# Moving the squared sums of T to pass six, and splitting the final normalisation over DVE, ScalarE and PE

## The diff under test

Three edits.

1. Pass five's partB loses its two instructions on T^2. Pass six's partA gets three in their place: T is put together again from its two halves in `HS[1]`, squared with the outdegree, and added to `acc[:, 1, :]`. `nA[6]` goes from 5 to 8, `nB[5]` from 3 to 1.

2. The variance of h. The blocks are cut into four chunks `CK` of 16, 15, 12 and 6. DVE centres chunk by chunk, ScalarE squares each chunk, PE multiplies the squares by a matrix of ones and accumulates them in one PSUM bank (`psV`, up to four blocks side by side, 512 columns), and DVE folds the four with one reduce. The wide square and reduce on DVE are gone. While ScalarE and PE do this, DVE forms 2x + bias in place in `X`, so that two wide instructions per chunk are left after the variance instead of three.

3. The end. For each chunk DVE scales, adds, and takes the statistics; ScalarE takes the roots of the chunk and then normalises the blocks below MID = 46 with one Identity activation each, whose scale and bias are per-partition operands (`RST`, `NMB`); `norms` on DVE makes these two for chunk c-1 after the wide instructions of chunk c. Blocks 46 to 48 are normalised by DVE. SP writes the output in four chunks and the last partial block, each as its chunk is ready.

```diff
--- before.py
+++ after.py
@@ -220,6 +220,9 @@
         MVT = E1[:, 10000:10000 + NB * 2].rearrange("p (b f) -> p b f", b=NB)
         SDT = E1[:, 10200:10200 + NB]
         RST = E1[:, 10300:10300 + NB]
+        NMB = E1[:, 10400:10400 + NB]
+        CK = ((0, 16), (16, 31), (31, 43), (43, NB))
+        MID = 46
 
         banks = ctx.enter_context(nc.psum_tensor("banks", [P, 8, 512], f32))
         ps = [banks[:, i, :] for i in range(8)]
@@ -231,6 +234,7 @@
         TOP4 = F[:, 5 * 4 * P:8 * 4 * P].rearrange("p (u k f) -> p u k f", u=3, k=4)
         psT4, psL4 = (ps[2], ps[5]), (ps[3], ps[6])
         psT, psL, psS = ps[2], ps[3], ps[4]
+        psV = ps[6]
         psZ = (banks[:, 0:2, 0:2 * EDG], banks[:, 2:4, 0:2 * EDG])
         psH = ps[4:6]
 
@@ -334,7 +338,11 @@
         nsd_ready = sem("nsd_ready")
         lvar_ready = sem("lvar_ready")
         lsd_ready = sem("lsd_ready")
+        centered = sem("centered")
+        squared = sem("squared")
+        norm_made = sem("norm_made")
         y_ready = sem("y_ready")
+        y_rest = sem("y_rest")
         out_done = sem("out_done")
 
         block = ctx.enter_context(nc.Block())
@@ -492,11 +500,15 @@
                         sp.wait_ge(w_copied, j * MU + (h + 1))
                         sp.dma_start(P4[:, h], rows_d[:, ds(t + 4 * h, 4), :]).then_inc(p_in[h], 16)
 
+            for lo, hi in CK:
+                sp.wait_ge(y_ready, min(hi, MID))
+                if hi == NB:
+                    sp.wait_ge(y_rest, 1)
+                full = min(hi, NB - 1)
+                sp.dma_start(out[lo * P:full * P, :].rearrange("(b p) f -> p b f", p=P), T[:, lo:full, 0:P]).then_inc(out_done, 16)
             nl = (NB - 1) * P
-            sp.wait_ge(y_ready, NB)
-            sp.dma_start(out[0:nl, :].rearrange("(b p) f -> p b f", p=P), T[:, 0:NB - 1, 0:P]).then_inc(out_done, 16)
             sp.dma_start(out[nl:N, :], T[0:LASTN, NB - 1, 0:P]).then_inc(out_done, 16)
-            sp.wait_ge(out_done, 32)
+            sp.wait_ge(out_done, 16 * (len(CK) + 1))
 
 
         @block.gpsimd
@@ -739,10 +751,17 @@
                 messages(j * 2 + 1, 0)
             exp(steps * 2, 1)
             messages(steps * 2, 1)
+            for c, (lo, hi) in enumerate(CK):
+                act.wait_ge(centered, c + 1)
+                act.activation(Q[:, lo:hi, 0:P], FB1[:, lo:hi, :], ACT.Square).then_inc(squared, 1)
             act.wait_ge(nvar_ready, 1)
             act.activation(drow[:, 0:P], vrow[:, 0:P], ACT.Sqrt, bias=epsc[:, 0:1]).then_inc(nsd_ready, 1)
-            act.wait_ge(lvar_ready, NB)
-            act.activation(SDT, MVT[:, :, 1], ACT.Sqrt, bias=epsc[:, 0:1]).then_inc(lsd_ready, 1)
+            for c, (lo, hi) in enumerate(CK):
+                act.wait_ge(lvar_ready, hi)
+                act.activation(SDT[:, lo:hi], MVT[:, lo:hi, 1], ACT.Sqrt, bias=epsc[:, 0:1]).then_inc(lsd_ready, 1)
+                act.wait_ge(norm_made, c + 1)
+                for b in range(lo, min(hi, MID)):
+                    act.activation(T[:, b, 0:P], FB1[:, b, :], ACT.Identity, bias=NMB[:, b:b + 1], scale=RST[:, b:b + 1]).then_inc(y_ready, 1)
 
 
         @block.tensor
@@ -951,9 +970,14 @@
                 sums(pe.snap(i * 2 + 2), 0)
             _, last = units(pe, ENG.PE, NB - 1, 2)
             last_messages(last, psH[0])
-            for k in range(2):
-                pe.wait_ge(nsum_ready, k + 1)
-                pe.matmul(ps[7][:, k * P:(k + 1) * P], ones[:, :], acc[:, k, 0:P], start=True, stop=True).then_inc(nsum_done, 1)
+            pe.wait_ge(nsum_ready, 1)
+            pe.matmul(ps[7][:, 0:P], ones[:, :], acc[:, 0, 0:P], start=True, stop=True).then_inc(nsum_done, 1)
+            for c, (lo, hi) in enumerate(CK):
+                pe.wait_ge(squared, c + 1)
+                for b in range(lo, hi, 4):
+                    k = min(4, hi - b)
+                    ins = pe.matmul(psV[:, 0:k * P], ones[:, :], Q[:, b:b + k, 0:P], start=(b == 0), stop=(b + k == NB), skip_group_check=True)
+            ins.then_inc(nsum_done, 1)
 
 
         @block.vector
@@ -1097,6 +1121,10 @@
                     link(tt(XQ, XQ, u, ALU.add))
                     link(tt(XQ, XQ, qd, ALU.mult))
                     link(tt(acc[:, 1, :], acc[:, 1, :], XQ, ALU.add))
+                    t = HS[1][:, ds(b, 1), :].rearrange("p a f -> p (a f)").bitcast(f32)
+                    link(tt(XQ, t[:, 0:EDG], t[:, EDG:PW], ALU.add))
+                    link(stt(XQ, XQ, odeg[:, ds(b, 1)], XQ, ALU.mult, ALU.mult))
+                    link(tt(acc[:, 1, :], acc[:, 1, :], XQ, ALU.add))
 
             def partB(q, b, par):
                 if q <= 5:
@@ -1112,8 +1140,6 @@
                     cpr(TR[:, par, EDG:ROW], wn[:, ds(b, 1)])
                     tt(QT[:, par, :], psL[:, EDG:2 * EDG], biasQ[:, :], ALU.add)
                     link(cpr(TR[:, par, 0:EDG], psL[:, 0:EDG]))
-                    link(tt(R1[:, 0:EDG], TR[:, par, 0:EDG], TR[:, par, 0:EDG], ALU.mult))
-                    link(stt(acc[:, 1, :], R1[:, 0:EDG], odeg[:, ds(b, 1)], acc[:, 1, :], ALU.mult, ALU.add))
                     split(q, b, par, TR[:, par, 0:EDG], EDG)
 
             XQ = XN[:, :, :].rearrange("p a f -> p (a f)")[:, 0:EDG]
@@ -1146,8 +1172,8 @@
                     tt(h[1], t, top, ALU.subtract).then_inc(h_ready, len(LB[n - 2]))
             v.wait_ge(h_ready, NB)
             v.sem_inc(x_ready, NB)
-            nA = {1: 2, 2: 1, 3: 5, 4: 6, 5: 7, 6: 5}
-            nB = {1: 1, 2: 1, 3: 1, 4: 1, 5: 3, 6: 0}
+            nA = {1: 2, 2: 1, 3: 5, 4: 6, 5: 7, 6: 8}
+            nB = {1: 1, 2: 1, 3: 1, 4: 1, 5: 1, 6: 0}
             for q in range(1, PASSES + 1):
                 if q == 2:
                     link(ts(deg[:, :], deg[:, :], 1.0, None, ALU.add))
@@ -1318,34 +1344,48 @@
             v.wait_ge(nsum_done, 1)
             mean, anr = mrow[:, 0, 0:P], drow[:, 0:P]
 
-            def wide(row):
-                return row.unsqueeze(1).broadcast_to([P, NB, P])
+            def wide(row, n):
+                return row.unsqueeze(1).broadcast_to([P, n, P])
             link2(ts(mean, ps[7][:, 0:P], 1.0 / N, None, ALU.mult))
             for k in range(GSETS):
                 v.wait_ge(g_out[k], len(range(k, NSET, GSETS)) * 16)
-            link2(tt(FB1, T[:, :, 0:P], wide(mean), ALU.subtract))
-            link2(ts(FB1[:, NB - 1, :], FB1[:, NB - 1, :], rmask[:, 0:1], None, ALU.mult))
-            link2(tt(Q[:, :, 0:P], FB1, FB1, ALU.mult))
-            link2(v.tensor_reduce(acc[:, 1, 0:P], Q[:, :, 0:P].rearrange("p b f -> p f b"), AX.X, ALU.add))
-            v.sem_inc(nsum_ready, 1)
+            for lo, hi in CK:
+                ins = tt(FB1[:, lo:hi, :], T[:, lo:hi, 0:P], wide(mean, hi - lo), ALU.subtract)
+                if hi == NB:
+                    link2(ins)
+                    ins = ts(FB1[:, NB - 1, :], FB1[:, NB - 1, :], rmask[:, 0:1], None, ALU.mult)
+                ins.then_inc(centered, 1)
+            link2(stt(X[:, :, :], X[:, :, :], 2.0, wide(ngb[:, 1, :], NB), ALU.mult, ALU.add))
             v.wait_ge(nsum_done, 2)
-            ts(vrow[:, 0:P], ps[7][:, P:2 * P], 1.0 / N, None, ALU.mult).then_inc(nvar_ready, 1)
+            link2(v.tensor_reduce(vrow[:, 0:P], psV[:, 0:4 * P].rearrange("p (k f) -> p f k", k=4), AX.X, ALU.add))
+            ts(vrow[:, 0:P], vrow[:, 0:P], 1.0 / N, None, ALU.mult).then_inc(nvar_ready, 1)
             v.wait_ge(nsd_ready, 1)
             link2(v.reciprocal(anr, anr))
             link2(tt(anr, anr, ngb[:, 0, :], ALU.mult))
-            link2(tt(FB1, FB1, wide(anr), ALU.mult))
-            link2(tt(FB1, FB1, wide(ngb[:, 1, :]), ALU.add))
-            link2(stt(FB1, X[:, :, :], 2.0, FB1, ALU.mult, ALU.add))
-            for b in range(NB):
-                ins = v.bn_stats(STT[:, b, :], FB1[:, b, :])
-            link2(ins)
-            for b in range(NB):
-                v.bn_aggr(MVT[:, b, :], STT[:, b, :]).then_inc(lvar_ready, 1)
-            v.wait_ge(lsd_ready, 1)
-            link2(v.reciprocal(RST, SDT))
-            with v.Fori(0, NB) as b:
-                ts(row(T, b), FB1[:, ds(b, 1), :].rearrange("p a f -> p (a f)"), MVT[:, ds(b, 1), 0:1].rearrange("p a f -> p (a f)"),
-                   RST[:, ds(b, 1)], ALU.subtract, ALU.mult).then_inc(y_ready, 1)
+
+            def norms(c):
+                lo, hi = CK[c]
+                v.wait_ge(lsd_ready, c + 1)
+                link2(v.reciprocal(RST[:, lo:hi], SDT[:, lo:hi]))
+                stt(NMB[:, lo:hi], MVT[:, lo:hi, 0], -1.0, RST[:, lo:hi], ALU.mult, ALU.mult).then_inc(norm_made, 1)
+
+            v.wait_ge(centered, len(CK))
+            v.wait_ge(squared, len(CK))
+            for c, (lo, hi) in enumerate(CK):
+                link2(tt(FB1[:, lo:hi, :], FB1[:, lo:hi, :], wide(anr, hi - lo), ALU.mult))
+                link2(tt(FB1[:, lo:hi, :], FB1[:, lo:hi, :], X[:, lo:hi, :], ALU.add))
+                if c:
+                    norms(c - 1)
+                for b in range(lo, hi):
```

(9 more changed lines are left out.)

## The computation

```python
x = _layernorm(x + L0(x))   # 3 rounds of (t + scatter_add(t[src], dst)) / 2
x = _layernorm(x + L1(x))   # graph convolution, degree-normalised
x = _layernorm(x + L2(x))   # the same with PReLU
x = _layernorm(x + L3(x))
```

```python
out = _bn(h, n_gamma, n_beta) + x    # mean and variance of h over the N nodes
x   = _layernorm(x + out)            # so the layer norm is of 2x + bn(h)
```

## Where the time went without the edit

| | |
|---|---|
| time of three runs | 6753.95, 6757.25, 6762.34 us (median 6757.25) |
| the profiled execution | 6749.94 us, its span 6748.3 us |
| PE, DVE, ACT, POOL busy | 60%, 52%, 39%, 25% of the span |
| passes one to five | 1115 to 2727 us |
| pass six with the gather on GpSimd | 2727 to 5091 us |
| edge stage | 5096 to 6637 us |
| final stage | 6637 to 6748 us |

### Profiler output for the unedited kernel

One profiled execution on the slowest core, in us unless ns is written; L12 is line 12 of the kernel. 1 busy time (PEld: TensorE's weight loads), 2 busy tenths in 40 slices (PEclk: granted clock), 3 DMA queues, 4 the chain that ended last, 5 costly groups with the idle time before them and its releaser, 6 DMA issues.

```text
span 6748.3 us, 117320 instructions
## 1 busy us (share of the span) xinstructions
PE 4055.1 (60%) x30833; PEld 3494.4 (52%) x30834; DVE 3483.0 (52%) x11972; ACT 2599.6 (39%) x5401; POOL 1716.9 (25%) x2055
## 2 busy tenths in 40 slices
PE   5666557999999999311111111111187988888882
PEld 2222225999999999211111111111187888777772
DVE  7999886555677766100000000000027888888787
ACT  2467886444555544100000000000045666655552
POOL 1000000000000012676777677776700000000000
PEclk8887778999999999655555555555599999999996
DMA  2112224777777777533333333333384444444341
GB/s 62 59 78 90 95 97 162 256 255 260 254 260 253 259 258 254 157 108 99 110 110 108 106 112 102 108 111 107 102 273 126 132 125 123 119 113 110 106 109 51
DMA packets 316571, 975.56 MB, mean 145 GB/s; under 512 B 56932, under 2 KB 135708, under 8 KB 297548
## 3 DMA queue, kind: packets, MB, share of 16 engines
q1 hardware_dynamic: 246579, 755.43, 33.8%
q0 software_dynamic: 68320, 218.57, 11.1%
q10 hardware_dynamic: 1593, 0.80, 0.0%
HBM read 777.04 MB, written 197.54 MB: 144 GB/s over the span
## 4 chain that ended last, share of the span: by engine, by line
issue 36%; DVE 28%; PE 26%; ACT 3%; DMA 3%; DVEq 2%; ACTq 1%; SPq 0%; POOL 0%; PEld 0%; POOLq 0%; PEldq 0%
PE banks L836 21%; DVE F L1035 6%; DVE F L1036 4%; DVE E L1233 3%; DMA AB<-counts_d 2%; DVE E L1229 2%; DVE E L1240 2%; PE banks L805 1%; DVE E L1210 1%; DVE od L1127 1%; PE banks L913 1%; DVE E L1235 1%; ACT E L719 1%; PE banks L908 1%; PE banks L920 1%
## 5 line engine op out<-in xcount | busy, mean ns | idle before, releaser
L666 ACT ACTIVATE BX<-AB 128x1664 fp32r<-128x1664 uint16 x588 | 855.2, 1483 | 2385.7 <-remote 1482.0
L571 POOL DMA_INDIRECT E<-table_d,IX x1563 | 1479.9, 947 | 644.7 <-issue 644.7
L836 PE MATMUL banks<-HS,AB 128*128 128x256 f32 (+1 forms) x7350 | 1061.2, 292 | 938.4 <-issue 922.6
L836 PE MATMUL banks<-HS,BX 128*128 128x256 f32 (+1 forms) x7056 | 1045.3, 291 | 933.9 <-issue 930.8
L836 PEld LDWEIGHTS banks<-HS,AB 128*128 128x128 f32 x7350 | 974.6, 196 | 974.8 <-issue 959.3
L836 PEld LDWEIGHTS banks<-HS,BX 128*128 128x128 f32 x7056 | 954.0, 196 | 976.7 <-issue 976.6
L1075 DVE TENSOR_REDUCE US<-banks 128x128 f32<-128x256 f32 (+1 forms) x294 | 124.9, 425 | 2421.5 <-remote 1490.3
L805 PE MATMUL banks<-F 128*128 128x392 bf16 x2368 | 622.3, 413 | 399.1 <-DVE F L1036 258.7
L1035 DVE TENSOR_SCALAR F<-F,front 128x392 bf16<-128x392 f16 x2368 | 747.3, 316 | 78.1 <-PE banks L805 70.9
L548 POOL CAST HS<-TOP 128x128 f32 (+3 forms) x245 | 102.6, 419 | 2507.6 <-DVE TOP L1052 2504.4
L805 PEld LDWEIGHTS banks<-F 128*128 128x128 bf16 x2368 | 270.0, 114 | 751.4 <-issue 706.7
(11 more groups left out here) (219 smaller groups left out, 3896.7 us busy)
## 6 DMA issues: line engine op xcount, KB each, us to landing
AB<-counts_d SPq DMA_DIRECT2D x294, 832.0 KB
AB<-counts_d SPq DMA_DIRECT2D x294, 768.0 KB
E<-rows_d SPq DMA_DIRECT2D x452, 260.0 KB, 3.2
rows_d<-E POOLq DMA_DIRECT2D x99, 1040.0 KB
counts_d<-stage SPq DMA_DIRECT2D x49, 1600.0 KB, 5.2
E<-dst_d SPq DMA_DIRECT2D x452, 128.0 KB, 3.2
E<-table_d,IX POOLq DMA_INDIRECT x1563
table_d<-TR POOLq DMA_DIRECT2D x49, 65.0 KB, 3.4
```

The source lines that it names most:

```text
L571: g.indirect_dma_start(GS[:, t % (GSET * GSETS), :], None, table_d, bass.IndirectOffsetOnAxis(ap=IX[:, t:t + 1], axis=0)).then_inc(g_in[k] ...
L666: act.activation(BX[:, par, lo:hi], ab_low[:, par, lo:hi], ACT.Copy).then_inc(low_expanded, 1)
L836: ins = pe.matmul(agg[par][:, 0:wide], w, HS[u][:, s, 0:wide], start=(s == 0), stop=(s == NB - 1))
```

## On the chip

New time over old: 0.9923, so faster.

The changed kernel took 6705.8 us (median of four runs, 6705.35 to 6706.75) and the kernel before 6757.61 us (median of four) on the same chip. The ratio is 0.9923, with a 95% interval of 0.9906 to 0.9940, so it is faster by 51.8 us. The forecast was 6711 us and 46.5 us less, with 6702 to 6719 us as its own range; both medians lie in it. The profiled execution took 6705.64 us, of which 1.7 lie outside its span.

What follows compares the result with a forecast made beforehand. No single bound: waits spread over all engines, each stage read separately, the final stage a serial, nearly all-DVE chain. 8.3 + 30.5 + 7.8 - 0.1 = 46.5 us off the 6757.25 median gives 6710.8; own range 6702 to 6719.

Steps and rivals of the forecast that it cites:

- centring to the first scaling, S: Final stage, variance: squares on ScalarE and PE let the first scaling start 8.3 us earlier.
- PE on the squares: Final stage: PE sums 6272 columns in 12.3 us, the first 3.4 us at the low clock, and ends last.
- S to the last value: Final stage, scaling and normalising: 35.5 us against 66.0, gaining 30.5; ScalarE bounds it from chunk 1 on.
- last value to the end: Output in chunks: the end comes 4.3 us behind the last value instead of 12.1, gaining 7.8.
- Identity at 0.39: ScalarE's normalising in the final stage: 0.39 us per two-pointer Identity, the upper end; at 0.29 the time is 2 us less.
- Passes five and six: Moving the sums on T^2: +0.1 us in all, bounds -1.8 and +1.1; pass five's period unchanged, pass six's instructions mostly covered.
- the gain of 0.90 at the end of pass five: Last blocks' rows go out 0.90 us earlier, and the gather with them; bounds 0 and 1.8.
- PE at 1.2 GHz over all squares: Rival, final stage: PE stays at the low clock, 8.3 us later, nothing gained in the variance: 6719 us; chance 0.12.
- Table loads: Rival, final stage: ScalarE loads tables between root and Identity, about five loads, 6.4 us: 6717 us; chance 0.06.
- Pass five faster by 43 us: Rival, pass five: removing two instructions shortens each block by 0.90 us: 6668 us; chance 0.03.
- The edge stage's loop: Rival, edge stage: shifted DVE addresses add 0.2 us issue wait per turn, 45 us: 6756 us, or slower; chance 0.06.
- The gather slowed down: Rival, pass six: DVE's added instructions delay GpSimd by 20 to 60 us: 6731 to 6771 us; chance 0.07.

Runs made afterwards that it cites:

- e3_unroll_only: Kernel before with only its last DVE loop of 49 normalising instructions written out with fixed addresses: 6739.58 us, ratio 0.9971.
- e8_old_var: Changed kernel with the variance's wide square and reduce on DVE as before, 2x + bias following on DVE: 6724.59 us, ratio 0.9951.
- e4_one_dma: Changed kernel with the first 48 blocks written by one DMA after the last value: 6720.75 us, ratio 0.9947.
- e7_no_bias: Changed kernel with ScalarE's 46 Identity instructions turned into copies with scale but no bias: 6711.21 us, ratio 0.9931.
- e1_move_only: Kernel before with only the sums on T^2 moved from pass five to pass six: 6758.79 us, ratio 1.0001.
- e9_warm_pe: Changed kernel with five unneeded 512-column matmuls on PE between the sum of h and the squares: 6713.64 us, ratio 0.9929.
- e2_final_only: Changed kernel without the move of the sums on T^2, which stay in pass five: 6715.1 us, ratio 0.9934.
- e11_best_no_pool: Changed kernel with the T^2 move undone, squares and ones in f32r, DVE normalising the chunks' last 1, 2, 3 and 3 blocks: 6717.09 us, ratio 0.9934.
- e12_early_x: Changed kernel with f32r squares, DVE normalising some blocks of each chunk, and 2x + bias on DVE during pass six's gather: 6704.96 us, ratio 0.9916.
- the first comparison: Changed kernel against the kernel before: medians 6705.8 and 6757.61 us, ratio 0.9923.
- the second: Changed kernel, unedited, measured again against the kernel before: 6713.24 against 6760.0 us, ratio 0.9937.

## Looking back

### Why the prediction was right

**The final stage, step by step.** In us, from the timelines of both:

| step | before | forecast | after |
|---|---|---|---|
| centring to the first scaling, S | 28.1 | 19.8 | 19.6 |
| PE on the squares | none | 12.3 | 12.50 |
| S to the last value | 66.0 | 35.5 | 35.1 |
| last value to the end | 12.1 | 4.3 | 4.2 |

The three gains are 8.4, 30.9 and 7.9 where the sum had 8.3, 30.5 and 7.8. (By its own terms the forecast's PE ends at 6646.4 + 12.3 = 6658.7 and not 6658.9, which would make S 0.2 us earlier.) The inner points of the middle one, written down engine by engine, lie as close: DVE has scaled and added chunk 1 at S + 13.3 (13.45), ScalarE ends chunk 1 at S + 27.7 (27.95), chunk 2 at S + 33.2 (33.5). DVE waits at the third and the fourth root, as the schedule had it.

What each edit gave of these 47.3 us, from the kernels that leave one out or do one alone: 19.4 from writing the loop out (`e3_unroll_only`), 14.5 from the squares on ScalarE and PE with 2x + bias beside them (`e8_old_var`), 7.9 from the output by chunks (`e4_one_dma`). That leaves 5.5 for sharing the normalisation between DVE and ScalarE; this last is a difference, and no kernel shows it alone. The split also takes it that the shares add up, though the first is measured on the kernel before and the other two on the changed one.

**Identity at 0.39.** The forecast took the upper of two rows; measured from one to the next, it is 0.386. As far as the row goes this is luck. L607's 0.393 is how long an instruction with one pointer lasts; the schedule needed the distance between neighbours with two. The copies behind the 0.29 last 0.392 each as well, so the two rows are one price, seen once as a length and once as a distance. Identity with two pointers lasts 0.478 us, and neighbours overlap by 0.09 us, which brings the distance back to 0.386. Taking 0.29 would have been 2 us off, about what `e7_no_bias` gained (2.3).

**Passes five and six.** The step was +0.1 with bounds of -1.8 and +1.1, and no measurable effect is what `e1_move_only` shows. Pass five's period is unchanged, and DVE waits longer for PE instead (its timeline, which answers to the last of the earlier trace rows):

```profile
2703.96 0.42 DVE L1099 TENSOR_REDUCE US<-banks 128x128 f32<-128x256 f32 x1 [1.49 <-PE banks L855]
...
2710.94 0.42 DVE L1099 TENSOR_REDUCE US<-banks 128x128 f32<-128x256 f32 x1 [1.47 <-PE banks L855]
```

The forecast said 1.57 for this wait. The two terms of the step were both off. The price after the last block was sized at 1.05 and is 1.3 (4.20 - 2.92, the gaps between dependent instructions counted in), above the step's upper bound. And the gain of 0.90 at the end of pass five is hardly there. From the pass's last L1075 (L1099) to the first gather instruction it is 15.96 to 16.90 us in the five kernels without the move, 16.3 in the mean, and 15.37 to 16.80 in the nine with it, 16.0 in the mean. GpSimd takes up a block's rows only when the DMAs with the rows of the block before have landed, so it waits for them instead, as POOL shows before and after:

```profile
2723.70 0.30 POOL L548 CAST HS<-TOP 128x129 f32 x1 [3.25 <-DMA q_d<-QT]
```

```profile
2722.84 0.30 POOL L560 CAST HS<-TOP 128x129 f32 x1 [4.70 <-DMA q_d<-QT]
```

That the first gather instruction came 1.07 us earlier in this trace (2727.33 against the earlier trace rows) is chance: in `e1_move_only` it came at 2733.32, and over all traces it lies between 2727.0 and 2737.7. It gave nothing at the end either: pass six's last reduce came 1.07 later. A microsecond at that place is less than what the gather differs by from kernel to kernel (2184.6 to 2187 us).

**The rivals.** *PE at 1.2 GHz over all squares* fell: in the two windows above it stayed at 0.51 for 3.5 us and was at 1.00 for the rest, just as the earlier trace rows have it for the start of the edge stage. Its mechanism exists, and its whole price here is the 1.7 us that `e9_warm_pe` takes away. *Table loads* fell: the changed kernel has four like the one before, and none lies between a root and an Identity. The only one in the final stage stands behind the squares, while DVE is busy with 2x + bias (ACT's timeline):

```profile
6653.34 1.28 ACT L758 ACT_TABLE_LOAD   x1
```

*Pass five faster by 43 us* fell with `e1_move_only` and the period above. *The edge stage's loop* fell: its "issue" idle time is what it was in the earlier trace rows, as DVE by form shows in the changed kernel:

```profile
L1242 DVE TENSOR_SCALAR E<-DTG,negb 128x8 f32 x225 | 51.9, 231 | 44.5 <-issue 44.5
```

*The gather slowed down* fell: 2187 us against 2185.7, though DVE does half as much again beside it (a window of the changed kernel, which answers to the first of the earlier trace rows):

```profile
3000.00:3500.00 500.00, 70.26 (x187) 53.73 (x187) 11.61 (x36) 11.43 (x8) 343.97 (x373) 0.50 0.36 105
```

**What stays open.** The profiled execution has 2.9 us more ahead of the final stage. Of these, 1.3 are the moved instructions. 0.5 is PE's sum, 1.23 instead of 0.70, at a granted clock of 0.50 instead of 1.00, which isn't the move's, since `e2_final_only` has it too. The rest lies in pass six, and nothing shows it to be the change's. The edge stage took from 1544.5 to 1550.6 us in the kernels whose code for it is untouched. The three without the move and with the new final stage or the loop written out (`e2_final_only`, `e3_unroll_only`, `e11_best_no_pool`) are at 1549.9 to 1550.6, those with the move at 1544.5 to 1548.2; but the kernel before has no move either and is at 1545.7. The idle time before the instruction of the earlier trace rows, which the rival named, is 44.6 us in both `e12_early_x` and `e11_best_no_pool`, the two ends of this range, so the difference lies elsewhere. Whether this is a place in the program or chance wasn't settled. Nor was why the first comparison gave 5 us more than the sum: the second gave 46.8, and one interval holds both.

### What to carry to other kernels

In a serial tail, write down each engine's schedule from rows of the same operation, and look for the engine that is late next: taking 7.3 us from PE gave 3.0, taking 4.3 from ScalarE gave 2.3. Look first at what costs nothing elsewhere: a loop of 49 turns written out gave two fifths of this gain, and chunked output a sixth. Work moved to an idle engine or stretch is only free if nothing shares a resource with it; look for instructions of the neighbour that have grown.

### What the runs showed of the hardware that was not expected

- A wide fp32 TENSOR_TENSOR on GpSimd (128 x 6272, 10.67 and 13.94 us) held one DVE instruction for its whole length: 10.26 us for one of usually 0.35, and 12.65 for one of usually 0.16. A DVE instruction between them with one input in PSUM kept its 0.68 us. It works the other way too: beside a DVE instruction of 6.77 us one of GpSimd's indirect DMAs took 6.29 us instead of 0.94, though the one that started with it took its 0.94.
- PE summed the same 6272 columns in 10.80 us in fp32 with 26 matmul records, all at a granted clock of 1.00 (2.4 GHz), and in 5.18 us in f32r with 13 records, though the clock was 0.50 for the first 3.4 us there.
- A DVE instruction in a loop over a register had 0.30 us of idle time ahead of it, and none when the loop was written out: 0.65 against 0.26 us from one to the next for the same work.
